# The final layer norm of a two-block model: from a pass of its own on turned activations to rows of tokens inside the second FFN

## What was changed

In the second layer's FFN the loops over pairs are written out. GpSimd adds the attention's result `xT` to the saved `x0T`, pair by pair, from the attention's end on. DVE adds the FFN's result and the bias to that sum in one instruction on 128 partitions (`final_x`), into `fin`, of which there are two. At the end of each step PE turns the pair before into rows of tokens in PSUM (`turn`). In the next step, between `gated` of the second and of the third chunk, DVE sums along the rows, scales the sum to the negative mean and adds it (`row_means`). Behind its third GELU, ACT squares the centred rows of the pair two before, four instructions that each sum along the row as well (`row_squares`). The rows of all pairs stay in SBUF. Behind the last GELU ACT loads the table for Ln and Exp and makes the factors of pairs 0 to 6 at once, then those of pair 7 (`row_scales`). DVE multiplies the odd pairs, GpSimd the even ones, in place, and SyncE stores the pairs in their order, each when it is multiplied. PE's mean and variance matmuls, ACT's copies and `last_norm` on four engines are gone.

```diff
-        lin_b = [fsb(f"lin_b{k}", [128, T]) for k in range(2)]
-        lc_b = [fsb(f"lc_b{k}", [128, T]) for k in range(2)]
-        lsq_b = [fsb(f"lsq_b{k}", [128, T]) for k in range(2)]
-        lr_b = [fsb(f"lr_b{k}", [128, T]) for k in range(2)]
-        foT = [fsb(f"foT{k}", [128, T]) for k in range(2)]
-        fout = [fsb(f"fout{k}", [128, XB, D]) for k in range(2)]
+        fin = [fsb(f"fin{k}", [128, T]) for k in range(2)]
+        rows = fsb("rows", [128, PAIRS, XB, D])
+        row_sum = fsb("row_sum", [128, XB])
+        less_row = fsb("less_row", [128, XB])
+        dev = fsb("dev", [128, XB, D])
+        dev_sum = fsb("dev_sum", [128, PAIRS, XB])
+        row_rstd = fsb("row_rstd", [128, PAIRS, XB])
...
-        fps(s1, "of_pV", [128, T])
+        pR = fps(s1, "pR", [128, XB, D])
...
             o_pairs = out.rearrange("(i s) (b p) d -> i p (s b) d", s=2, p=128)
-
-            def store(n, q):
-                sp.wait_ge(L["rows_copied"], L0["rows_copied"] + n + 1)
-                sp.dma_start(o_pairs[n], fout[q][:]).then_inc(stored[q], 16)
-
-            with sp.Fori(0, PAIRS // 2) as i:
-                store(2 * i, 0)
-                store(2 * i + 1, 1)
-            for q in range(2):
-                sp.wait_ge(stored[q], 16 * (PAIRS // 2))
+            for n in range(PAIRS):
+                sp.wait_ge((even_rows, odd_rows)[n % 2], n // 2 + 1)
+                sp.dma_start(o_pairs[n], rows[:, n]).then_inc(stored, 16)
+            sp.wait_ge(stored, 16 * PAIRS)
...
+                def turn(n):
+
+                    pe.wait_ge(Q["x_updated"], Q0["x_updated"] + n + 1)
+                    if n == 0:
+                        pe.wait_ge(LNS["log_variance"], PAIRS * DEPTH)
+                    else:
+                        pe.wait_ge(rows_centred, n)
+                    for b in range(XB):
+                        mm = nc.tensor.transpose(pR[:, b, :], fin[n % 2][:, 128 * b:128 * b + 128], ident[:])
+                    mm.then_inc(fin_turned, 1)
+
                 down(0, 0)
                 down(0, 1)
-                step(1)
-                with pe.Fori(2, PAIRS) as i:
-                    step(i)
-                down(PAIRS - 1, NC - 1)
+                if l < DEPTH - 1:
+                    step(1)
+                    with pe.Fori(2, PAIRS) as i:
+                        step(i)
+                    down(PAIRS - 1, NC - 1)
+                else:
+                    for i in range(1, PAIRS):
+                        step(i)
+                        turn(i - 1)
+                    down(PAIRS - 1, NC - 1)
+                    turn(PAIRS - 1)
 
             for l in range(DEPTH):
                 attention(l)
                 feed(l)
-                pe.wait_ge(FF["x_updated"], PAIRS * (l + 1))
-            last_norm(DEPTH)
+                if l < DEPTH - 1:
+                    pe.wait_ge(FF["x_updated"], PAIRS * (l + 1))
...
+                def row_squares(n):
+                    act.wait_ge(rows_centred, n + 1)
+                    if n > 0:
+                        act.wait_ge(dev_squared, n)
+                    for b in range(XB):
+                        mm = nc.scalar.activation(dev[:, b, :], rows[:, n, b, :], ACT.Square, accum_out=dev_sum[:, n, b:b + 1])
+                    mm.then_inc(dev_squared, 1)
+
+                def row_scales(k, a, b):
+                    act.wait_ge(dev_squared, b)
+                    nc.scalar.activation(row_rstd[:, a:b], dev_sum[:, a:b], ACT.Ln, scale=1.0 / D, bias=eps[:]).then_inc(row_logs, 1)
+                    act.wait_ge(row_logs, k + 1)
+                    nc.scalar.activation(row_rstd[:, a:b], row_rstd[:, a:b], ACT.Exp, scale=-0.5).then_inc(rstd_rows, 1)
+
                 nc.scalar.preload_act_table_set("gelu_and_others")
                 step(0, True)
                 norm_square(l, PAIRS - 1)
...
                 norm_ln(l, PAIRS - 1)
                 norm_exp(l, PAIRS - 1)
                 nc.scalar.preload_act_table_set("gelu_and_others")
-                with act.Fori(2, PAIRS) as i:
-                    step(i, False)
+                if l < DEPTH - 1:
+                    with act.Fori(2, PAIRS) as i:
+                        step(i, False)
+                else:
+                    for i in range(2, PAIRS):
+                        step(i, False)
+                        if i < PAIRS - 1:
+                            row_squares(i - 2)
+                    nc.scalar.preload_act_table_set("natural_log_exp_and_others")
+                    row_squares(PAIRS - 3)
+                    row_squares(PAIRS - 2)
+                    row_scales(0, 0, PAIRS - 1)
+                    row_squares(PAIRS - 1)
+                    row_scales(1, PAIRS - 1, PAIRS)
...
+                def final_x(n):
+                    dve.wait_ge(Q["down_chunk"], Q0["down_chunk"] + NC * (n + 1))
+                    dve.wait_ge(x_summed, n + 1)
+                    if n >= 2:
+                        dve.wait_ge(fin_turned, n - 1)
+                    nc.vector.scalar_tensor_tensor(out=seqs(fin[n % 2][:]), in0=seqs(pO[:]), scalar=f["b2"][:, 0:1],
+                                                   in1=x0T[:, 2 * n:2 * n + 2, :], op0=ALU.add, op1=ALU.add
+                                                   ).then_inc(Q["x_updated"], 1)
+
+                def row_means(n):
+                    dve.wait_ge(fin_turned, n + 1)
+                    nc.vector.tensor_reduce(row_sum[:], pR[:], AX.X, ALU.add).then_inc(rows_summed, 1)
+                    dve.wait_ge(rows_summed, n + 1)
+                    nc.vector.tensor_scalar(less_row[:], row_sum[:], -1.0 / D, None, ALU.mult).then_inc(mean_ready, 1)
+                    dve.wait_ge(mean_ready, n + 1)
+                    nc.vector.tensor_tensor(rows[:, n], pR[:], less_row[:].unsqueeze(2).to_broadcast([128, XB, D]), ALU.add
+                                            ).then_inc(rows_centred, 1)
+
+                def row_norm(n):
+                    dve.wait_ge(rstd_rows, n // (PAIRS - 1) + 1)
+                    nc.vector.tensor_tensor(rows[:, n], rows[:, n], row_rstd[:, n].unsqueeze(2).to_broadcast([128, XB, D]), ALU.mult
+                                            ).then_inc(odd_rows, 1)
+
+                def step(i):
                     gated(i, 0)
-                    if not first:
+                    if l < DEPTH - 1:
                         add_x(i - 1)
+                    else:
+                        final_x(i - 1)
                     gated(i, 1)
+                    if l == DEPTH - 1 and i > 1:
+                        row_means(i - 2)
                     gated(i, 2)
 
                 gated(0, 0)
...
                 norm_center(l, PAIRS - 1)
                 gated(0, 1)
                 gated(0, 2)
-                step(1, False)
-                step(2, False)
+                step(1)
+                step(2)
                 norm_out(l, PAIRS - 1)
-                with dve.Fori(3, PAIRS) as i:
-                    step(i, False)
-                add_x(PAIRS - 1)
+                if l < DEPTH - 1:
+                    with dve.Fori(3, PAIRS) as i:
+                        step(i)
+                    add_x(PAIRS - 1)
+                else:
+                    for i in range(3, PAIRS):
+                        step(i)
+                    row_means(PAIRS - 2)
+                    final_x(PAIRS - 1)
+                    row_norm(1)
+                    row_means(PAIRS - 1)
+                    for n in range(3, PAIRS, 2):
+                        row_norm(n)
...
+            pool.wait_ge(ATT["p_normalised"], TILES * DEPTH)
+            for n in range(PAIRS):
+                pool.wait_ge(ATT["x_updated"], PAIRS * DEPTH - PAIRS + n + 1)
+                if n > 0:
+                    pool.wait_ge(x_summed, n)
+                pair = x0T[:, 2 * n:2 * n + 2, :]
+                nc.gpsimd.tensor_tensor(pair[0:64], first_half(n), pair[0:64], ALU.add).then_inc(x_half, 1)
+                pool.wait_ge(x_half, n + 1)
+                nc.gpsimd.tensor_tensor(pair[64:128], second_half(n), pair[64:128], ALU.add).then_inc(x_summed, 1)
+            pool.wait_ge(x_summed, PAIRS)
+            pool.wait_ge(rstd_rows, 1)
+            for n in range(0, PAIRS, 2):
+                nc.gpsimd.tensor_tensor(rows[:, n], rows[:, n], row_rstd[:, n].unsqueeze(2).to_broadcast([128, XB, D]), ALU.mult
+                                        ).then_inc(even_rows, 1)
```

More of the change, by code:

```diff
@@ L232, in build @@
         LN_PER_STAGE = {n: PAIRS for n in "mean centred squared variance log_variance rstd normalised".split()}
-        LN_PER_STAGE |= {"input": 0, "turned": 0, "rows_copied": 0}
         vm_built = [sem(f"vm_built{k}") for k in range(2)]
@@ L239, in build @@
         LNS = {n: sem("ln_" + n) for n in LN_PER_STAGE}
+        x_half = sem("x_half")
+        x_summed = sem("x_summed")
+        fin_turned = sem("fin_turned")
+        rows_summed = sem("rows_summed")
+        mean_ready = sem("mean_ready")
+        rows_centred = sem("rows_centred")
```

(65 more changed lines are left out.)

## What the kernel has to compute

```python
def _layernorm(x, axis=-1, eps=1e-05):
    m = jnp.mean(x, axis=axis, keepdims=True)
    v = jnp.var(x, axis=axis, keepdims=True)
    return (x - m) / jnp.sqrt(v + eps)

def _layer(x, wqkv, qs, ksc, wo, lg, lb, w1, b1, w2, b2):
    ...
    h = h @ w1 + b1
    a, g = jnp.split(h, 2, axis=-1)
    h = a * jax.nn.gelu(g, approximate=False)
    x = x + h @ w2 + b2
    return x

for l in range(DEPTH):
    x = _layer(x, ...)
...
x = _layernorm(x + _L0_ffn_ref(x, ...), axis=-1)
```

## The kernel as it stood

| what | value |
|---|---|
| time, median of 3 runs (lowest to highest) | 1347.62 us (1346.88 to 1348.23) |
| time of the profiled execution, its span | 1350.58 us, 1348.5 us |
| busy over the span: PE, DVE, ACT, POOL | 89%, 81%, 66%, 53% |
| 1275 to 1285 us, in the second FFN: busy PE, DVE, ACT, POOL, of 10 us | 9.97, 4.48, 2.11, 0.00 us; granted clock 1.00 |
| one full step of the second FFN (from one down matmul of the first chunk to the next) | 8.03 us |
| 1307 to 1349 us, the final norm: busy PE, DVE, ACT, of 42 us | 26.36, 24.48, 20.66 us; granted clock 0.94 |
| the eight stores: size of one, median from issue to landing | 256 KB, 2.3 us |
| the fullest slice of DMA traffic behind 1320 us | 287 GB/s |

### One profiled run, no edit

One profiled execution on the slowest core, in us unless ns is written; L12 is line 12 of the kernel. 1 busy time (PEld: TensorE's weight loads), 2 busy tenths in 40 slices (PEclk: granted clock), 3 DMA queues, 4 the chain that ended last, 5 costly groups with the idle time before them and its releaser, 6 DMA issues. The chain is left out here.

```text
span 1348.5 us, 23819 instructions
## 1 busy us (share of the span) xinstructions
PE 1204.0 (89%) x8130; PEld 653.2 (48%) x8216; DVE 1098.3 (81%) x1212; ACT 896.1 (66%) x2170; POOL 717.4 (53%) x399
## 2 busy tenths in 40 slices
PE   5989898989898978589999999898799999998996
PEld 2544444444444434146666666433466666665332
DVE  2798999999999999389999998344899999993455
ACT  2857575757576664158988988632588988886325
POOL 1686868676767777156556665100566666551000
PEclk8899898989898989699999999999899999998999
DMA  6330303031212120121000000000011000000002
GB/s 178 116 111 25 129 17 120 31 102 44 89 48 78 50 75 0 34 63 25 23 23 23 23 24 18 1 8 0 24 25 25 23 23 23 19 14 9 0 0 63
DMA packets 41722, 58.27 MB, mean 43 GB/s; under 512 B 7386, under 2 KB 28612, under 8 KB 41668
## 3 DMA queue, kind: packets, MB, share of 16 engines
q1 hardware_dynamic: 41668, 57.57, 14.4%
HBM read 40.51 MB, written 2.36 MB: 32 GB/s over the span
## 5 line engine op out<-in xcount | busy, mean ns | idle before, releaser
L1605 POOL TENSOR_TENSOR hb<-hb,csb 128x1024 f32<-128x1024 f32 x128 | 301.1, 2359 | 132.9 <-DVE hb L1255 132.6
L1255 DVE TENSOR_TENSOR_SCAN hb<-dA,pB 128x1024 f32<-128x1024 f32 x128 | 290.7, 2283 | 8.0 <-PE pB L533 2.0
L552 PE MATMUL pY<-hb,ident 128*128 128x512 f32 x512 | 251.3, 615 | 5.3 <-POOL hb L1605 5.3
L1650 POOL TENSOR_TENSOR P<-P,rs 128x1024 f32<-128x1024 f32 x64 | 121.4, 1897 | 216.7 <-DVE rs L1425 216.7
L1637 POOL TENSOR_TENSOR qk<-t 128x1024 f32<-128x1024 f32 x64 | 155.2, 2425 | 131.2 <-DVE t L1384 131.2
L961 ACT ACTIVATE dA<-delta,nA 128x510 f32<-128x510 f32 x256 | 168.1, 711 | 68.8 <-DVE hb L1255 44.8
L1111 ACT ACTIVATE P<-P,rn 128x128 f32<-128x128 f32 x512 | 198.2, 395 | 2.6 <-DVE P L1417 2.6
L693 PE MATMUL pA<-wqkv,hT 128*128 128x512 f32 x256 | 128.2, 625 | 25.6 <-ACT qk_sq L1071 18.8
L552 PEld LDWEIGHTS pY<-hb,ident 128*128 128x128 f32 x512 | 99.1, 198 | 93.9 <-issue 74.7
L1246 DVE TENSOR_TENSOR pB<-du,pB 128x1024 f32<-128x1024 f32 x96 | 116.6, 1214 | 13.4 <-PE pB L536 9.2
L1111 ACT ACTIVATION_READ_ACCUMULATOR P<-P,rn 128x1 f32 x512 | 99.3, 194 | 0.0
(11 more groups left out here) (160 smaller groups left out, 2517.8 us busy)
## 6 DMA issues: line engine op xcount, KB each, us to landing
csb<-c_rows SPq DMA_DIRECT2D x64, 512.0 KB, 3.8
Vm<-V SPq DMA_DIRECT2D x64, 128.0 KB, 2.3
hT<-xT SPq DMA_DIRECT2D x64, 64.0 KB, 1.8
xin<-in_L_attn_x SPq DMA_DIRECT2D x8, 256.0 KB, 2.9
x0T<-xT SPq DMA_DIRECT2D x2, 1024.0 KB, 11.8
out<-fout SPq DMA_DIRECT2D x8, 256.0 KB, 2.3
wqkv<-in_L_ffn_wqkv SPq DMA_DIRECT2D x2, 768.0 KB
w1f<-in_L_ffn_w SPq DMA_DIRECT2D x2, 341.0 KB
```

Source lines behind the costliest of these rows:

```text
L552: mm = nc.tensor.matmul(pY[:, q // NG, :], ident[:], hb[HB[q]][:, k, :], start=False, stop=(q % NG == NG - 1 and k == 1), skip_group_check ...
L1255: nc.vector.tensor_tensor_scan(hb[HB[q]][:].rearrange("p k t -> p (k t)"), dA[q % NDA][:].rearrange("p k s t -> p (k s t)"), pB[:, q % 2]. ...
L1605: nc.gpsimd.tensor_tensor(hb[HB[q]][:], hb[HB[q]][:], csb[:, q % NG], ALU.mult).then_inc(hc_done, 1)
L1650: nc.gpsimd.tensor_tensor(P[j][:], P[j][:], rs[j % 2][:].unsqueeze(2).to_broadcast([128, HEADS, 128]), ALU.mult).then_inc(A["p_normalised" ...
```

## Timing with the edit

Change in run time: -1.7%.

The changed kernel takes 1323.80 us, median of 4 runs (1322.83 to 1327.79), against 1347.47 us before: a ratio of 0.983, with a 95% interval of 0.981 to 0.985. That is 23.7 us less; 1325 us was forecast. The profiled execution took 1324.07 us and spans 1322.3 us.

A forecast was written before the change was run, and what follows sets the result against it. PE was taken to bound the second FFN, waits between PE, ACT and DVE the norm. FFN growth of 1 to 1.5 us, remaining row work to 1321.6, and stores gave a span end near 1325.5; predicted 1325 us, range 1321 to 1330.

The forecast's parts named there:

- the first turn: Second FFN: the wait of the first turn of four transposes was expected to vanish in a stall already there.
- Room in the FFN: Second FFN: DVE's row work of 1.6 us fits its 2.02 us wait for PE; four 0.39 us squares fit ACT's idle time.
- The turn and what is given back: Each FFN step: four transposes add 0.45 to 0.5 us in a full pipeline; the single sum gives back about 0.3 us.
- Growth of the FFN: Second FFN as a whole: it was to grow by about 1 to 1.5 us.
- The tail: Behind the FFN: factors of pairs 0 to 6 near 1316, last multiply to about 1321.6, span end near 1325.5 us.
- the chain of pair 7: Behind the factors: DVE 2.3 us, ACT 2.6 us, DVE's last multiply 0.7 us, to about 1321.6, then store 2.9 us.
- PE's clock: Five full FFN steps: granted clock falls to half, 7.7 us more each, about 1363 us; slower given 0.02.

## Looking back

### Why the prediction was right, and where its terms were off

The time fell from 1347.5 to 1323.8 us, by 23.7 us, where 22.6 us were forecast (1347.6 to 1325), and the reason is the one that was given: behind the FFN only the last pairs' row work and the stores are left. The main cause, as measured: from the last sum of the FFN to the end of the span the kernel took 35.1 us before and 12.5 us after, while the FFN itself, whose full steps carry the row work, grew by 0.6 us. With the row work put back behind the FFN, and nothing else changed in what is computed, the kernel took 1332.6 us. By the traces, counted from ACT's load of the table for Ln and Exp inside the FFN, which stands ahead of the first turn, the form on rows, with the single sum and the written-out loops, saves 14.2 us, and the overlap with the FFN another 7.8 us: it takes 11.3 us off what is left behind the last sum and pays 3.6 us in the FFN.

- **The form.** The forecast did not part form and overlap, and the form is the larger share. On turned activations each pair went through DVE, PE, DVE, ACT, PE, ACT, ACT, DVE, PE and ACT in turn, with waits between them, 3.4 us for a pair. On rows DVE does a pair in 1.53 us without a wait, ACT's squares run beside it, and Ln and Exp work on 28 columns for seven pairs at once (0.32 and 0.23 us) instead of 512 for each pair (0.67 and 0.63 us).
- **Room in the FFN: right, but for the first turn.** DVE's row work was put at 1.6 us in a gap of 2.02 us; it takes 1.61 us and leaves 0.30 us. The first turn was to wait in a stall that is there already, behind ACT's two table loads (for Ln and Exp, and back to GELU). It waits for ACT for 1.15 us, and from the first of these loads to the down matmul of the first chunk of pair 2 it is 6.90 us before and 6.89 us after. But without turns in the FFN this stretch takes 6.24 us (1254.92 to 1261.16 with the row work behind the FFN): the first turn takes up 0.65 us that the single sum saves there.
- **The turn and what is given back: right in size, half right in cause.** A turn was put at 0.45 to 0.5 us in a full pipeline and costs 0.44 us (8.17 us with, 7.73 us without). The single sum was to give back 0.3 us; a step without turns is 0.30 us shorter, but only about 0.22 us of that is the sum's (with the sum in two halves a step takes 8.39 us); writing out the loops, which was not counted, is worth 0.09 us (8.03 to 7.94 us in the old kernel).
- **Growth of the FFN: mis-sized.** 1 to 1.5 us were forecast and 0.6 us came. Five full steps cost 0.14 us each, 0.7 us in all. The last stretch, from the down matmul of the first chunk of pair 7 to the end of the last sum, takes 6.35 us instead of 6.43 us. The turn of pair 6 falls there into PE's wait for the last product of the halves. The last sum starts 0.7 us later, behind the row means of pair 6, which the forecast had put behind the FFN; and it is one instruction of 0.74 us instead of two of 1.50 us.
- **The tail: the start of the stores was mis-sized.** The factors of pairs 0 to 6 were forecast for 1316, 1.1 to 1.6 us behind the last sum with the growth forecast, and came 1.3 us behind it. The terms named for it do not give that figure: row means and two rounds of squares at 1.6 us each are 4.8 us. The order made it right: the row means of pair 6 and the squares of pair 5 end before the last sum does. The squares had been taken from the attention's exponentials, 0.39 us each; they take 0.29 us. From the factors to the end 9.5 us were forecast (1316 to 1325.5), with the chain of pair 7 at the end and 1 us added for the stores; it took 11.3 us. The DMA engines are full from 1313.5 to 1321.0 us, and with half of the bytes stored the tail is 2.1 us shorter: the stores bind it. Their 7.5 us are close to the 7.3 us forecast, but they were to start 1 us after the factors and start 2.5 us after them: they go in order, and the first waits for GpSimd's multiply of 1.48 us. Another 1.3 us pass from the end of the traffic to the end of the span, where 0.5 us were left.
- **PE's clock: the danger did not come.** The granted clock of PE's work stays at 1.00, 2.4 GHz, in all full FFN steps of the changed kernel.

So the forecast was 1.2 us from the mark, and in part by luck. In the traces the FFN came out 0.4 to 0.9 us shorter than forecast and what follows the last sum 1.4 to 1.9 us longer (12.5 us instead of 10.6 to 11.1 us); and by the traces about 1.7 us of the 23.7 lie ahead of the changed stage, where nothing was forecast.

### What to carry to other kernels

A pass of small per-tile work that bounces between engines costs the sum of its handovers (here 3.4 us for a pair); look first for the axis on which one engine can do a whole tile without waiting, and then for a gap in the stage before that is longer than this work: the idle time ahead of that engine's instruction, in the row of that instruction, is the number to compare (here 2.02 us for 1.61 us of work). The Trainium skill, in Perfetto Trace Analysis under Optimization Strategy, says of a kernel whose stages have different limits that interleaving them may help; the runs here agree, with 7.8 us for the interleaving, but more (14.2 us) came with the shorter chain. When all work is made ready at one moment, as here, the stores can become the last limit: compare their bytes over the fullest rate in the trace (2.10 MB at 287 GB/s, 7.3 us) with what still has to be computed, and start them sooner if they are longer.

### What the runs showed of the hardware

**VectorE and GpSimd slow each other.** The multiplies by the factors, from the instructions that touch `rows` in the changed kernel at the end (durations in ns: shortest, median, longest):

```profile
L1467 DVE TENSOR_TENSOR rows<-rows,row_rstd x4: 691/1200/1522, 1311.1 to 1315.6; 128x512 f32<-128x512 f32 x4
...
L1639 POOL TENSOR_TENSOR rows<-rows,row_rstd x4: 1036/1480/1483, 1311.2 to 1315.0; 128x512 f32<-128x512 f32 x4
```

DVE's multiply of the same size, two operands in SBUF, took 0.69 us in all eight cases before, with GpSimd idle; now the four take 0.69, 0.88, 1.52 and 1.52 us. The one that keeps 0.69 us starts 0.1 us ahead of GpSimd's first. DVE's subtraction of the same size with one operand in PSUM took 0.69 us even at 1312.70, with GpSimd busy. The Trainium skill, SBUF — State Buffer, under Who interferes with whom, says that a DVE instruction with two SBUF inputs contends with a GpSimd instruction that reads SBUF; the trace agrees with it, at 0.69 against 1.52 us. GpSimd's first multiply, for which the first store waits, takes 1.48 us beside DVE's, and its second, beside DVE's work in PSUM, 1.04 us. So some 0.4 us of the tail may hang on this; no run here tried it.

**Waits in a loop and written out.** The product of the first chunk and the matmul that it waits for, in the kernel before and in the same kernel with these loops written out:

```profile
1287.24 1.02 PE L667 MATMUL pGU<-hn,w1f 128*128 x2
...
1288.46 0.75 DVE L1517 SCALAR_TENSOR_TENSOR hid<-pGU,b1f,gl 128x512 f32<-128x512 f32 x1 [1.93 <-PE pGU L667]
```

```profile
1276.75 1.02 PE L667 MATMUL pGU<-hn,w1f 128*128 128x512 f32 x2
...
1277.86 0.75 DVE L1525 SCALAR_TENSOR_TENSOR hid<-pGU,b1f,gl 128x512 f32<-128x512 f32 x1 [1.83 <-PE pGU L667]
```

In two of the three products of a step DVE starts 0.20 us behind the matmul in the loop and 0.09 to 0.10 us written out. Not every wait gains: PE's down matmul starts 0.06 us behind DVE's sum in the loop and 0.15 us written out. A step is shorter by 0.09 us in all; why is not shown.

**The same instructions, 1.5 us apart.** Just ahead of the second FFN PE is busy for 3.1 to 3.2 of each 5 us in the kernel before, and its granted clock falls (1.00 from 1225 to 1230 us, 0.62 from 1230 to 1235 us). When it rises again differs from one execution to the next. The first gate matmul of the FFN, in the kernel before, in the changed one, and in the one with half of the stores, whose instructions up to there are the same as the changed kernel's:

```profile
1235.62 1.91 PE L663 MATMUL pGU<-hn,w1f 128*128 128x512 f32 x2
```

```profile
1232.85 1.02 PE L663 MATMUL pGU<-hn,w1f 128*128 128x512 f32 x2
```

```profile
1233.15 1.92 PE L663 MATMUL pGU<-hn,w1f 128*128 128x512 f32 x2
```

At half clock (0.50 from 1230 to 1235 us with half of the stores) it takes 1.9 us instead of 1.0. The kernel with half of the stores ends the attention's last square at 1201.4 us like the changed one, and loads ACT's table for Ln and Exp in the FFN 1.5 us after it (1257.20 against 1255.68 us). The kernel before has the slow matmul too, so that is 1.5 us of the 4.2 us by which its trace and the changed kernel's differ ahead of the change. Another 0.2 us are the single sum's, of pair 0, from ACT's table load for GELU to the one for Ln and Exp (16.3 us before, 16.1 us after, 16.3 us with the sum in two halves). Another 2 us arise in the first 40 us: the first scan starts at 41.2 and 40.9 us in the two traces with the old norm, and at 38.8 to 39.1 us in the four with rows, though its instructions are the same in all six. Whether the change has a part in it was not tried and stays open.
